# Layer-1 guard products from the high key halves, two heads at once in the two halves of TensorE's rows, in batches of four; queries in four buffers

### What is the reference?

```python
def _L1_gnn_ref(node_matrix, adjacency_matrix, Wks, Wqs, Wvs, Wo):   # 8 heads, key_dim 64
    adj = jnp.maximum(adjacency_matrix, jnp.eye(n))
    keys, queries, values = (jnp.einsum('nj,hjk->hnk', node_matrix, W) for W in (Wks, Wqs, Wvs))
    atts = jnp.einsum('hqk,hmk->hqm', queries, keys) / key_dim ** 0.5
    atts = atts - 1e+16 * (1.0 - adj)[None, :, :]
    atts = jax.nn.softmax(atts, axis=-1)
    return jnp.einsum('hqm,hmk,hko->qo', atts, values, Wo)
# layer 1
h = jnp.maximum(_layernorm(x, axis=-1), 0.0)
x = x + _L1_gnn_ref(h, adj, ...)
```

### What does the change do?

Guard products take only the high halves of queries and keys, 64 rows of a matmul instead of 128. The keys of the second head of a pair are stored with the low half first, so that its high half lies in rows 64 to 127 and that of the first head in rows 0 to 63. A batch is four such matmuls (two stretches of 512 keys for both heads, heads alternating) into four banks, and VectorE reads a batch in two operations of 1024 columns. There are 16 batches for a pair, at fixed half steps, and a batch waits until both reads of the batch before are done. The transposes and the output projection use the same banks, since the bank they had is taken; the projection's 48 matmuls stand in one step. Queries have one buffer for each pair of heads and are loaded at step 12 for the pair after the next, instead of at step 0 for the next pair into one of two buffers. The ring of mask stages has 3 places instead of 6.

```diff
@@ -1065,20 +1064,24 @@
     GROUPS = 4
     PER = NT // GROUPS
     MC = N // QB
-    GUARDS = 2 * SUB * MC
+    BATCHES = SUB * MC // 2
+    READS = 2 * BATCHES
     CW = 512
     CH = N // CW
     CHUNKS = SUB * CH
     M1_USES = HP + SUB
     ROW_OPS = CH + 1
     MASK_OPS = 2 + SUB * ROW_OPS
-    FIRST_G, LAST_G = 2, 28
+    TWO_FIRST = [4, 7]
+    FIRST_POS = TWO_FIRST + [24 + 5 * i // 2 for i in range(BATCHES - 2)]
+    OTHER_POS = TWO_FIRST + [16 + 3 * i for i in range(BATCHES - 2)]
     CROW_STEP = 30
     MT_LATE = 10
-    S_RING = 6
+    Q_STEP = 12
+    S_RING = 3
     K = D + 1
     O_SCALE = 16.0
-    COPY_STEP, NORM_STEP, TURN_STEP, BACK_STEP, WO_STEP, STORE_STEP = LAG, 3, 5, 7, 11, 28
+    COPY_STEP, NORM_STEP, TURN_STEP, WO_STEP, STORE_STEP = LAG, 3, 6, 9, 28
     EXP_SCALE = 1.0 / (QK_SCALE * QK_SCALE * D ** 0.5)
 
...
-    def guards_of(mb):
-        def upto(step):
-            return GUARDS * min(max(step - FIRST_G + 1, 0), LAST_G - FIRST_G + 1) // (LAST_G - FIRST_G + 1)
-        return range(upto(mb - 1), upto(mb))
+    def batches_of(hp, mb, half):
+
+        return [b for b, pos in enumerate(OTHER_POS if hp else FIRST_POS) if pos == 2 * mb + half]
...
-        QA = sb("d_QA", [P, 2, 2, QB], F16)
-        QL = sb("d_QL", [P, 2, 2, QB], F16)
+        QA = sb("d_QA", [P, HP, 2, QB], F16)
+        QL = sb("d_QL", [P, HP, 2, QB], F16)
...
-        gd = [pb(f"d_gd{i}", [P, QB]) for i in range(2)]
+        gd = [pb(f"d_gd{x}", [P, 2, QB]) for x in range(2)]
         acc = [pb(f"d_acc{i}", [P, QB]) for i in range(2)]
-        misc1 = pb("d_misc1", [P, QB])
...
@@ -1189,15 +1190,16 @@
             cols = slice(i * PER * P, (i + 1) * PER * P)
             for x in range(2):
                 row = (2 * hp + x) * D
-                sp.dma_start(KA[0:D, par, x, cols], DR["kh"][row:row + D, cols]).then_inc(s_KA[par][i], 16)
-                sp.dma_start(KA[D:P, par, x, cols], DR["kl"][row:row + D, cols]).then_inc(s_KA[par][i], 16)
-
-        def load_q(sp, par, hp, nb):
+                for half, name in enumerate(("kh", "kl")):
+                    at = (half ^ x) * D
+                    sp.dma_start(KA[at:at + D, par, x, cols], DR[name][row:row + D, cols]).then_inc(s_KA[par][i], 16)
+
+        def load_q(sp, hp, nb):
             for x in range(2):
                 row = (2 * hp + x) * D
                 for half in range(2):
-                    sp.dma_start(QA[half * D:(half + 1) * D, par, x, :], DR["qh"][row:row + D, bass.ds(nb * QB, QB)]).then_inc(s_Q[par], 16)
-                sp.dma_start(QL[0:D, par, x, :], DR["ql"][row:row + D, bass.ds(nb * QB, QB)]).then_inc(s_Q[par], 16)
+                    sp.dma_start(QA[half * D:(half + 1) * D, hp, x, :], DR["qh"][row:row + D, bass.ds(nb * QB, QB)]).then_inc(s_Q[hp], 16)
+                sp.dma_start(QL[0:D, hp, x, :], DR["ql"][row:row + D, bass.ds(nb * QB, QB)]).then_inc(s_Q[hp], 16)
...
@@ -1258,13 +1261,13 @@
 
             def body(nb, first):
                 for hp in range(HP):
-                    nxt, par = (hp + 1) % HP, (hp + 1) % 2
+                    nxt = (hp + 1) % HP
                     for mb in range(NT):
                         step = hp * NT + mb
-                        if mb == 0:
+                        if mb == Q_STEP:
 
                             wait_apart(sp, s_S, nb * TILES + (hp * PAIR + CREDIT), s_passed)
-                            load_q(sp, par, nxt, nb if hp < HP - 1 else (nb + 1) % NB)
+                            load_q(sp, (hp + 2) % HP, nb if hp < HP - 2 else (nb + 1) % NB)
                         if mb % PER == PER - 1:
 
...
-            def guard(it, gi, mask_count=None):
-
-                s, x, c = gi // (2 * MC), gi // MC % 2, gi % MC
+            def guard(it, b, mask_count=None):
+
+                s, c = divmod(b, MC // 2)
                 if mask_count is not None:
                     dve.wait_ge(s_mk, mask_count)
-                if gi >= 2 or not isinstance(it, int):
-                    dve.wait_ge(s_gm, it * GUARDS + (gi - 1))
-                wait_apart(dve, s_G, it * GUARDS + (gi + 1), s_passed)
-                nc.vector.tensor_tensor_reduce(out=junk[:, gi % 2, :], in0=gd[gi % 2][:, :], in1=MR[:, s, c * QB:(c + 1) * QB],
-                                               scale=1.0, scalar=-3.0e38, op0=ALU.add, op1=ALU.max,
-                                               accum_out=gm[:, x, s, c:c + 1]).then_inc(s_gm, 1)
-                if gi == GUARDS - 1:
-                    dve.wait_ge(s_gm, it * GUARDS + (gi + 1))
+                for x in range(2):
+                    if b or x or not isinstance(it, int):
+
+                        wait_apart(dve, s_gm, it * READS + (2 * b + x), s_passed)
+                    if x == 0:
+                        wait_apart(dve, s_G, it * BATCHES + (b + 1), s_passed)
+                    nc.vector.tensor_tensor_reduce(out=junk[:, :], in0=gd[x][:, :, :].rearrange("p j n -> p (j n)"),
+                                                   in1=MR[:, s, c * 2 * QB:(c + 1) * 2 * QB],
+                                                   scale=1.0, scalar=-3.0e38, op0=ALU.add, op1=ALU.max,
+                                                   accum_out=gm[:, x, s, c:c + 1]).then_inc(s_gm, 1)
+                if b == BATCHES - 1:
+                    dve.wait_ge(s_gm, it * READS + READS)
                     nc.vector.reduce_max(cm[:, :, :], gm[:, :, :, :], AX.X).then_inc(s_cm, 1)
                     dve.wait_ge(s_cm, it + 1)
                     nc.vector.tensor_scalar(cmh[:, :, :].rearrange("p s x -> p x s"), cm[:, :, :], -1.0 / C_ROW, None, ALU.mult).then_inc(s_cmh, 1)
 
-            def copy_crows(it, par):
...
-            def add_rows(nb, s):
-                if s == 0:
+            def add_rows(nb, half):
+                if half == 0:
                     dve.wait_ge(s_x, nb * 16 + 16)
-                dve.wait_ge(s_m1w, nb * M1_USES + (HP + s + 2))
-                nc.vector.scalar_tensor_tensor(out=xr[:, s, :], in0=misc1[:, :], scalar=1.0 / (O_SCALE * W_SCALE),
-                                               in1=xr[:, s, :], op0=ALU.mult, op1=ALU.add).then_inc(s_m1, 1)
+                dve.wait_ge(s_m1w, nb * M1_USES + (HP + 2 * half + 3))
+                nc.vector.scalar_tensor_tensor(out=xr[:, 2 * half:2 * half + 2, :], in0=gd[half][:, :, :],
+                                               scalar=1.0 / (O_SCALE * W_SCALE), in1=xr[:, 2 * half:2 * half + 2, :],
+                                               op0=ALU.mult, op1=ALU.add).then_inc(s_m1, 2)
 
             def finish(nb, hp, mb):
...
-                if hp == HP - 1 and (mb - WO_STEP - 2) % 3 == 0 and 0 <= s < SUB:
-                    add_rows(nb, s)
+                if hp == HP - 1 and mb == WO_STEP:
+                    for half in range(2):
+                        add_rows(nb, half)
 
             mask_setup(0, 0)
 
             for ci in range(CHUNKS):
                 mask_chunk(0, 0, ci)
-                for gi in range(2 * (ci - CH), 2 * (ci - CH) + 2):
-                    if gi >= 0:
-                        guard(0, gi, 2 + ROW_OPS * (gi // (2 * MC) + 1) if gi % (2 * MC) == 0 else None)
-            for gi in range(2 * (CHUNKS - CH), GUARDS):
-                guard(0, gi, MASK_OPS if gi % (2 * MC) == 0 else None)
+                if ci >= CH and ci % 2:
+                    b = (ci - CH) // 2
+                    guard(0, b, 2 + ROW_OPS * (2 * b // MC + 1) if 2 * b % MC == 0 else None)
+            for b in range((CHUNKS - CH) // 2, BATCHES):
+                guard(0, b, MASK_OPS if 2 * b % MC == 0 else None)
...
+                            for b in batches_of(hp, mb, x):
+
+                                row = 2 * b // MC + 1
+                                count = nb * MASK_OPS + (MASK_OPS + 2 + ROW_OPS * row) if hp == HP - 1 and 2 * b % MC == 0 else None
+                                guard(nb * HP + (hp + 1), b, count)
...
-            def guard(it, par, gi, count):
-                s, x, c = gi // (2 * MC), gi // MC % 2, gi % MC
-                if gi == 0:
-                    pe.wait_ge(s_Q[par], count * 96 + 96)
-                if s == 0 and x == 0 and c % (MC // GROUPS) == 0:
-                    pe.wait_ge(s_KA[par][c // (MC // GROUPS)], count * 64 + 64)
-                if gi >= 2 or not isinstance(it, int):
-
-                    pe.wait_ge(s_gm, it * GUARDS + (gi - 1))
-                nc.tensor.matmul(gd[gi % 2][:, :], QA[:, par, x, s * P:(s + 1) * P], KA[:, par, x, c * QB:(c + 1) * QB],
-                                 start=True, stop=True).then_inc(s_G, 1)
+            def guard(it, nxt, b, count, blk):
+
+                s, c = divmod(b, MC // 2)
+                par = nxt % 2
+                if b == 0:
+                    pe.wait_ge(s_Q[nxt], blk * 96 + 96)
+                if s == 0:
+                    pe.wait_ge(s_KA[par][c], count * 64 + 64)
+                if b or not isinstance(it, int):
+
+                    pe.wait_ge(s_gm, it * READS + 2 * b)
```

(142 more changed lines are left out.)

8 lines of the change are left out of this document (3 added, 5 removed).

### What did one profiled run look like?

One profiled execution on the slowest core, in us unless ns is written; L12 is line 12 of the kernel. 1 busy time (PEld: TensorE's weight loads), 2 busy tenths in 40 slices (PEclk: granted clock), 3 DMA queues, 4 the chain that ended last, 5 costly groups with the idle time before them and its releaser, 6 DMA issues.

```text
span 5032.8 us, 130841 instructions
## 1 busy us (share of the span) xinstructions
PE 4610.0 (92%) x43788; PEld 2228.4 (44%) x43788; DVE 3457.4 (69%) x7237; ACT 3111.0 (62%) x5769; POOL 3456.3 (69%) x2969
## 2 busy tenths in 40 slices
PE   6699999999999699599999999999999999998998
PEld 3222222222222244155555555555555555555554
DVE  4399999999998433666657557558557467566566
ACT  3455555555555333277777677677677677677775
POOL 2377777767677200188888788788788788788786
PEclk9899999999999899699999999999999999999999
DMA  3244545535542233624324234234324234234233
GB/s 129 80 153 140 150 126 159 150 129 153 148 129 85 87 111 105 187 76 123 112 83 140 83 102 135 88 89 134 97 81 148 86 88 136 84 99 135 83 108 116
DMA packets 424778, 584.56 MB, mean 116 GB/s; under 512 B 45633, under 2 KB 234049, under 8 KB 419073
## 3 DMA queue, kind: packets, MB, share of 16 engines
q1 hardware_dynamic: 418816, 558.72, 36.8%
q0 software_dynamic: 5120, 16.78, 1.2%
q10 hardware_dynamic: 128, 0.13, 0.0%
HBM read 498.66 MB, written 76.82 MB: 114 GB/s over the span
## 4 chain that ended last, share of the span: by engine, by line
POOL 43%; issue 16%; POOLq 1%; PE 0%; DVE 0%; DVEq 0%
POOL d_PL L1316 43%; POOLq L1315 1%; PE d_misc L1598 0%; DVE d_xr L1457 0%; POOLq L1110 0%; PE d_misc L1591 0%; POOLq L1322 0%; DVE d_oN L1450 0%; DVE d_oR L1442 0%; DVE d_oN L1448 0%; DVE d_oC L1434 0%; PE d_acc L1582 0%; DVE d_rd L1440 0%; DVEq L1456 0%; DVEq L1439 0%
## 5 line engine op out<-in xcount | busy, mean ns | idle before, releaser
L1316 POOL TENSOR_TENSOR d_PL<-d_PF,d_PH 128x512 f16<-128x512 f32 x2048 | 2357.8, 1175 | 705.5 <-ACT d_PH L1358 701.0
L1416 DVE CUSTOM_DVE_ANT_0 d_junk<-d_gd,d_MR 128x512 bf16<-128x512 f32 x2112 | 1442.4, 690 | 825.2 <-PE d_gd L1538 742.4
L1354 ACT ACTIVATE d_PF<-d_sc 128x512 f32<-128x512 f32 x2048 | 1231.1, 601 | 841.5 <-PE d_sc L1555 823.5
L748 DVE SCALAR_TENSOR_TENSOR b_P<-b_R,u,b_A 128x512 f32<-128x512 f32 x1792 | 1196.7, 742 | 95.5 <-ACT b_A L651 49.6
L1358 ACT ACTIVATE d_PH<-d_sc 128x512 f16<-128x512 f32 x2048 | 1235.8, 603 | 0.0
L1538 PE MATMUL d_gd<-d_KA,d_QA 128*128 128x512 f16 x2112 | 829.8, 393 | 200.0 <-DMA d_QL<-scratch_ql 140.0
L792 PE MATMUL b_acc<-b_P,V 128*64 128x512 f32 x4096 | 949.8, 603 | 47.0 <-DVE b_P L748 28.6
L1553 PE MATMUL d_sc<-d_QA,d_KA 128*128 128x512 f16 x2048 | 794.2, 388 | 34.9 <-issue 23.8
L1554 PE MATMUL d_sc<-d_QL,d_KB 128*128 128x512 f16 x2048 | 791.9, 387 | 0.0
L1555 PE MATMUL d_sc<-d_MT,d_idm 128*128 128x512 bf16 x2048 | 790.8, 386 | 0.0
L1574 PE MATMUL d_acc<-d_V,d_PH 128*128 128x64 f16 x8192 | 653.3, 195 | 0.0
(11 more groups left out here) (131 smaller groups left out, 3956.5 us busy)
## 6 DMA issues: line engine op xcount, KB each, us to landing
d_stage<-in_adj SPq DMA_DIRECT2D x288, 256.0 KB, 3.3
d_V<-scratch_v SPq DMA_DIRECT2D x131, 520.0 KB, 4.8
b_stage<-in_adjT SPq DMA_DIRECT2D x128, 512.0 KB, 5.0
b_rows<-in_adj SPq DMA_DIRECT2D x112, 512.0 KB, 4.1
d_MT<-scratch_mt SPq DMA_DIRECT2D x35, 1024.0 KB, 6.1
d_KA<-scratch_kh SPq DMA_DIRECT2D x272, 128.0 KB, 3.0
d_KA<-scratch_kl SPq DMA_DIRECT2D x272, 128.0 KB, 3.2
d_KB<-scratch_kh SPq DMA_DIRECT2D x264, 128.0 KB, 3.3
```

The source lines that it names most:

```text
L748: nc.vector.scalar_tensor_tensor(out=PT[:, m % P_STEPS, h, :], in0=R[:, par, h, :], scalar=T["u"][:, m, h:h + 1], in1=A[m % A_RING][:, :], ...
L1316: eng.tensor_tensor(PL[:, t % H_RING, :], PF[:, t % F_RING, :], PH[:, t % H_RING, :], ALU.subtract).then_inc(s_lowp if by_pool(t) else s_l ...
L1354: nc.scalar.activation(PF[:, t % F_RING, :], sc[t % 2][:, :], ACT.Exp, scale=EXP_SCALE)
L1416: nc.vector.tensor_tensor_reduce(out=junk[:, gi % 2, :], in0=gd[gi % 2][:, :], in1=MR[:, s, c * QB:(c + 1) * QB], scale=1.0, scalar=-3.0e3 ...
```

### How fast was the old version?

| | |
|---|---|
| time, median of 3 runs | 5037.2 us (5032.48 to 5038.34) |
| profiled execution: own time, span | 5034.53 us, 5032.8 us |
| mean granted TensorE clock (share of full speed) | 0.963 |
| busy over the span: PE, DVE, ACT, POOL | 92%, 69%, 62%, 69% |
| 3400 to 3800 us, a stretch of layer 1's attention: PE, DVE, ACT, POOL | 375.1, 259.6, 293.1, 325.5 us of 400 |
| same stretch, mean granted TensorE clock | 0.97 |

### What was predicted before the run?

TensorE bounds layer 1's attention at 90.4 us a pair; less 13.5 is 76.9, with friction 79. 32 x 11.4 = 365 us gained, less some 25 at the start: about 4700 us, range 4620 to 4820.

### What happened to the run time?

Run time went down by 2.4%.

The changed kernel takes 4913.8 us (median of 4, 4909.0 to 4919.3) against 5036.1 us: a ratio of 0.9758, 95% interval 0.9741 to 0.9775. That is 122 us less, where 336 us were forecast. The forecast named the right direction and a range of 4620 to 4820 us, which the time missed.

A forecast was written before the change was run, and what follows sets the result against it.

The forecast's parts named there:

- The wait for queries: TensorE in layer 1's attention: the wait goes, 4.2 us less a pair, and 1.6 us of slow clock behind it.
- That the two halves of the rows run side by side: Guard matmuls on TensorE: 64 a pair would cost half if row halves overlap, 6.9 us less a pair.
- The failed step: VectorE's reads: VectorE reads a batch in about 2.8 us, against 3.1 us between batches in the first pair.
- all friction: GpSimd starving and VectorE's reads near their spacing: 2 us a pair added, giving 79 us.
- waits in every batch only as a rival: No row overlap, TensorE waits every batch, banks serialise with lumps: over 13.5 us a pair, 5050 us; slower had 0.04.
- 0.8 us of such waits as a gain: TensorE's waits for VectorE's maxima may shrink by up to 0.8 us a pair.
- The lump of the projection: Projection's 48 matmuls in one lump, 10.4 us, outlast four waiting tiles, 4.6 us; GpSimd starves once a block.
- The start: Before and at the start of attention: some 25 us lost to the shorter mask ring and starting up.
- the case that only the overlap of the row halves fails: Guard matmuls on TensorE: if only the row halves' overlap fails, near 4870 us, outside the range; no own chance given.

### Why was the prediction wrong?

**The main cause of the measured gain is the early load of the queries.** With that alone in the kernel before (and the mask ring cut to three places, which makes the room), the kernel took 4880.7 us, 158 us less than before and 33 us less than the whole change. With the queries loaded late again in the changed kernel it took 5106.2 us, 192 us more than the changed kernel and slower than before. The guards in their new form took a part of that gain away again.

**The wait for queries: right.** It was forecast that TensorE's wait for the load in each pair of heads goes (4.2 us), and with it a stretch at half clock behind it (1.6 us), 5.8 us together. In the pair of heads that carries neither projection nor mask chunks, the time fell from 87.5 to 80.5 us by the early load alone, 7.0 us. In the mean of all pairs it fell by 4.9 (90.8 to 85.9). The first pair of a block gained 4.5, and the last only 1.6, where the shorter mask ring takes some back: VectorE's waits for mask stages went from none to 27.9 us in all. Behind one of the waits the granted clock was 0.50 (1.2 GHz) and then 0.71 of full in two microseconds each, and in the changed kernel, without the wait, it stayed at 1.00 around the same step of a pair.

**That the two halves of the rows run side by side: right; what it saves: too large.** Four half-row matmuls end 0.61 us after the first one starts, four full ones 1.03 us. The forecast priced a batch (four such matmuls) at 0.43 us of TensorE. But a step with a batch in its first half takes 2.68 us and one without 2.06, so the batch costs 0.62 us; with full rows it is 2.90, 0.84 us, which is four times the spacing of 0.21. So 16 batches take 9.9 us of a pair of heads instead of 13.4, and the saving of 6.9 us that was forecast was 3.5. (In whole kernels it was 4.4: with full rows in the batches again the kernel took 5076.5 us, since their round trip with VectorE, described below, is longer too.) The missing 0.19 us stand at the two edges. Among full-row matmuls the weights of the next (0.10 us) are loaded under the one before, and the starts are 0.22 us apart. At the batch the timeline shows TensorE's next full-row matmul 0.53 us after the first of the batch, while 2 x 0.216 us are streamed, and the batch itself starts about 0.1 us later than the spacing asks. The Trainium skill, "TensorEngine Tiling (Array Packing)", section Key Properties, says that a change of the tiling mode drains TensorE; the trace agrees, at 0.19 us for going into half rows and back, where a batch of full rows has no such gaps.

**The failed step: VectorE's reads.** The forecast set about 2.8 us for VectorE's two reads of a batch against 3.1 us between batches, and concluded that 2 us a pair of heads would cover all friction. Its sum left out that there is one set of four banks; it named waits in every batch only as a rival, together with row halves that don't overlap. A batch can't start before both reads of the last one are done, so the two engines take turns, and what counts is the round trip: 0.80 us from the batch's start to the first read, 2.65 us for two reads (0.20 us of them between the two), 0.06 us to the next batch, 3.51 us. In the first pair of heads of a block, batches are planned two and three half steps apart in turn, 1.25 steps in the mean. Where two half steps lie between, they came 3.51 us apart (TensorE waiting for the reads), and where three, 3.51 or 4.10 us; the mean was 3.65 us. With each read cut to half its columns (and half of the keys left out of the maxima), the round trip fell below the spacing, and the kernel took 4763.6 us, 150 us less, with the four pairs of heads of a block 6.4, 1.1, 4.9 and 4.3 us shorter. That is 4.3 us in the mean of all pairs on the path where 2 were allowed for everything, in a forecast that also counted 0.8 us of such waits as a gain. The Trainium skill, "TensorEngine Tiling (Array Packing)", section PSUM Bottleneck, warns that the emptying of the banks may become the limit once tiling makes TensorE four times quicker. The waits did grow here, to 20.0 us in 400 us for VectorE's maxima against 3.1 before. But the trace agrees with that reason only in part: with full rows in the same batches, and so without any tiling, the waits were 17.9 us in 400 us and the same in the long run (119.3 us against 116.7 from 2400 to 4850 us). What brought them is the batch with one set of banks.

**Mask chunks: not foreseen.** In the third and fourth pairs of heads of a block VectorE also makes the mask of the next block, in operations of 512 columns (chunks), and those grew from 0.85 to 1.20 us in the mean. The timeline of the changed kernel shows how one delays a batch (start, duration, engine, line):

```profile
3704.57 2.75 DVE L1404 TENSOR_SCALAR d_MR<-d_stage,d_brow 128x512 bf16<-128x512 f32 x2
3704.58 5.98 POOL L1320 TENSOR_TENSOR d_PL<-d_PF,d_PH 128x512 f16<-128x512 f32 x5 [0.62 <-ACT d_PH L1362]
...
3705.31 0.60 PE L1552 MATMUL d_gd<-d_KA,d_QA 64*128 64x512 f16 x4
3707.24 1.21 DVE L1423 CUSTOM_DVE_ANT_0 d_junk<-d_gd,d_MR 128x1024 bf16<-128x1024 f32 x1
...
3709.94 0.61 PE L1552 MATMUL d_gd<-d_KA,d_QA 64*128 64x512 f16 x4 [1.19 <-DVE d_gm L1423]
```

Two chunks hold VectorE for 2.75 us, the first read starts 1.93 us after its batch instead of 0.80, and the next batch comes after 4.63 us. Those pairs ended at 84.6 and 88.2 us instead of 79. That the loss needs the long reads as well is shown with the reads cut to half their columns, where the chunks stayed: these pairs took 79.7 and 83.9 us, the latter with about 4 us of the loop's end. With chunks of 16 instead of 512 columns the kernel took 4911.9 us, as long as the changed one, so their columns are little of it.

**The lump of the projection: harmless.** It was forecast that the 48 matmuls of the output projection, put into one step, would starve GpSimd. GpSimd did idle, as two rows of the changed kernel's timeline show,

```profile
3530.22 0.60 ACT L1358 ACTIVATE d_PF<-d_sc 128x512 f32<-128x512 f32 x1 [10.37 <-remote]
...
3531.38 6.88 POOL L1320 TENSOR_TENSOR d_PL<-d_PF,d_PH 128x512 f16<-128x512 f32 x6 [10.14 <-ACT d_PH L1362]
```

but TensorE is the limit, and for it the lump costs what the four parts did: the step takes 12.43 us against 2.06, 10.4 us more, and the four steps before took 5.05 against 2.46, 4 x 2.59 = 10.4 us.

**The start: right in size.** 25 us were set aside for it; the first score matmul of layer 1's attention came 17 us later (2117.3 against 2100.4 us).

Put together for a pair of heads: 79 us were forecast and 86.6 measured (from the start of one pair to that of the next, in the mean). An estimate of the parts, from the figures above: 3.4 us (6.9 - 3.5) are the row halves, 3.1 us (4.3 - 2 + 0.8) the reads, and 0.9 us (5.8 - 4.9) the queries with the shorter mask ring. The full-row guards in batches cost 5.2 us a pair over single guards with the same early queries (91.0 against 85.9), and the row halves gave back 4.4. The new form of the guards was a loss of 0.7 us a pair on the whole, where a gain of some 6 had been forecast. The 5.2 also hold parts that were not measured by themselves, such as the banks shared with the transposes and the projection, and other waits for mask stages (9.8 us in the one kernel, 27.9 in the other).

The forecast's price for the case that only the overlap of the row halves fails, 4870 us, doesn't come out of its own terms either: 4700 + 32 x 6.9 is about 4920. With full rows in the batches the kernel took 5076.5 us.

### What carries over to other kernels?

When work is put in batches, count the sets of buffers: with one set, producer and consumer take turns, and the sum of both with their latencies must fit the spacing, not the longer of the two. (That a second set would have cured it was not tried.) Price a change of TensorE's tiling at the seams too, since a short batch of half-row matmuls between full-row ones saved 0.22 us of 0.84 and not half of it. And where a diff bundles a small change (a load issued earlier) with a large one, look for the small one first in the waits: a wait of 4 us, back in nearly every one of 32 rounds, was worth more than the whole change (158 us alone, 122 with the rest).

### What did the runs show of the hardware that was not expected?

A VectorE operation that makes a mask from SBUF into SBUF (one float32 source) doesn't run beside a GpSimd subtraction. In the changed kernel, of the 256 such operations (chunks) after the first block's, 223 began while a GpSimd operation was under way. Of these, 187 ended 283 ns after its end in the median (281 to 287 ns from the 5th to the 95th percentile), whatever was left of it. The other 36 began in its last 0.1 us; 12 of them took their own 0.48 us, and 24 were held by the next GpSimd operation as well and lasted about 1.4 us. With 16 columns instead of 512 the end comes 29 ns after GpSimd's, in 138 of 256. Others (27 in the changed kernel) began up to 7 ns before the GpSimd operation, by their records, and were held all the same, as in the rows above. Chunks with no GpSimd operation beside them took 0.48 us. The Trainium skill, "SBUF — State Buffer", section Summary: rules for kernel authors, says that of a GpSimd operation and one of VectorE in a mode that uses two ports, or with two inputs in SBUF, the second to issue is blocked until the first has finished. The trace agrees for the chunks that began second; for the 27 the order of the records is the other way round, and whether a chunk is in such a mode no view tells. The same hold was there in the kernel before (234 of 256 chunks began under a GpSimd operation, and they ended 283 ns after it in the median). The chunks' mean length so follows from when they start beside GpSimd: 0.85 us before, 1.20 after, 0.91 with half reads. VectorE's reads of the guard banks, which take one operand from PSUM, kept their 1.22 us beside GpSimd throughout.
